# x in four contiguous blocks, thirteen fillers ahead of the first product, the first tile's scores in plain float32, and new first orders on every engine

### What does this kernel compute?

```python
theta, phi, g = conv1x1(x, theta_w, theta_b), conv1x1(x, phi_w, phi_b), conv1x1(x, g_w, g_b)
scores = einsum('bcn,bcm->bnm', theta, phi)          # 1024 x 1024 for each image
y = einsum('bnm,bcm->bnc', softmax(scores), g).reshape(B, C, H, W)
x = (1 - w) * x + w * conv1x1(y, wz_w, wz_b)

q, k, v = Wq x + bq, Wk x + bk, Wv x + bv            # 16, 16 and 128 channels
att = softmax(q^T k / 4)
out = gamma * (v att^T)
return Wf concat(out, x) + bf
```

### What was edited?

The host lays x out as four contiguous blocks of 256 positions in device memory, and each of the four loads reads one of them. On TensorE thirteen fillers instead of eight stand ahead of A; the three between the bias product `tb` and theta 0 go to behind theta 0; the product `ub` moves from behind theta 0 to behind the first part of tile 1, and its result to another bank; the other four fillers go. The scores of tile 0 are made first and as one float32 matmul for each part, from a float32 theta (`theta_full`, a new ScalarE step `thf`) and x as loaded, with theta 1 behind the first part; tile 1 keeps its three float32r matmuls and follows, with the g products between its parts. ScalarE takes exp0 0 ahead of theta 2 and 3, and the VectorE list changes to match. From tile 2 on the lists are nearly as before.

```diff
@@ -31,7 +31,6 @@
 SHIFT_ROW = 2 * CK
 CHUNKS = 4
 G_COLS = P + 1
-X_CUTS = (0, PAIR, HALF, HALF + PAIR, N)
 TURNED = 1
 PE_ORDER = (
-    "warm 8, A, tb, warm 3, theta 0, ub, warm 3, s0x 0 0, s0x 1 0, warm 1, s0x 0 1, s0x 0 2, s0x 0 3, s0x 1 1, g 0, "
-    "s0x 1 2, s0x 1 3, theta 1, theta 2, g 1, theta 3, g 2, s0 2 0, s0 2 1, turn 0 0, turn 0 1, g 3, s0 3 0, s0 3 1, "
-    "turn 1 0, turn 1 1, s0 4 0, s0 4 1, turn 2 0, pv0 0 0, pv0 0 1, pv0 0 2, turn 2 1, pv0 0 3, turn 3 0, s0 5 0, "
...
+    "warm 13, A, tb, theta 0, warm 3, s0x 0 0, theta 1, s0x 0 1, s0x 0 2, s0x 0 3, g 0, s0x 1 0, ub, s0x 1 1, s0x 1 "
+    "2, g 1, s0x 1 3, theta 2, theta 3, s0 2 0, g 2, turn 0 0, s0 2 1, turn 0 1, g 3, s0 3 0, s0 3 1, turn 1 0, turn "
+    "1 1, s0 4 0, s0 4 1, turn 2 0, pv0 0 0, pv0 0 1, pv0 0 2, turn 2 1, pv0 0 3, turn 3 0, s0 5 0, s0 5 1, yT 0, "
...
 ACT_ORDER = (
-    "x 0, thh 0, x 1, x 2, x 3, gh 0, thh 1, thh 2, exp0 0, thh 3, gh 1, gh 2, exp0 1, hi 0 0, hi 0 1, gh 3, exp0 2, "
...
+    "x 0, thf, thh 0, x 1, x 2, x 3, gh 0, thh 1, exp0 0, gh 1, thh 2, thh 3, exp0 1, gh 2, hi 0 0, hi 0 1, gh 3, "
+    "exp0 2, hi 1 0, hi 1 1, hi 2 0, exp0 3, hi 2 1, hi 3 0, take 0, exp0 4, hi 3 1, yh 0, exp0 5, hi 4 0, hi 4 1, "
...
 DVE_ORDER = (
-    "a, wu, hb 0, xl 0, thl 0, hb 1, xl 1, xl 2, xl 3, max0 0, u 0, bias 0, gl 0, thl 1, max0 1, bias 1, thl 2, thl "
-    "3, u 1, gl 1, gs, wzf, u 2, gl 2, max0 2, lo 0 0, bias 2, lo 0 1, u 3, inv 0, max0 3, lo 1 0, gl 3, lo 1 1, "
+    "a, xl 0, hb 0, thl 0, xl 1, xl 2, wu, xl 3, max0 0, hb 1, u 0, gl 0, bias 0, thl 1, max0 1, gs, bias 1, thl 2, "
+    "thl 3, u 1, wzf, gl 1, u 2, gl 2, max0 2, lo 0 0, bias 2, lo 0 1, u 3, inv 0, max0 3, lo 1 0, gl 3, lo 1 1, "
     "wqk, bias 3, max0 4, lo 2 0, bias 4, lo 2 1, lo 3 0, max0 5, inv 1, bias 5, lo 3 1, yl 0, max0 6, lo 4 0, bias "
     "6, zd 0, inv 2, lo 4 1, max0 7, bias 7, lo 5 0, lo 5 1, zl 0, setupd, lo 6 0, inv 3, yl 1, lo 6 1, lo 7 0, k 0, "
     "q 0, zd 1, lo 7 1, yl 2, zl 1, zd 2, zl 2, k 1, q 1, yl 3, vl 0, k 2, q 2, zd 3, k 3, q 3, zl 3, max1 0, max1 "
@@ -148,6 +147,7 @@
         x_raw = sb("x_raw", [P, N])
         x_hi, x_lo = sb("x_hi", [P, N], f32r), sb("x_lo", [P, N], f32r)
         theta_hi, theta_lo = sb("theta_hi", [P, N], f32r), sb("theta_lo", [P, N], f32r)
+        theta_full = sb("theta_full", [P, P])
         head_loaded, rest_loaded, w_g_loaded = sem("head_loaded"), sem("rest_loaded"), sem("w_g_loaded")
-        x_loaded = [sem(f"x_loaded_{c}") for c in range(len(X_CUTS) - 1)]
+        x_loaded = [sem(f"x_loaded_{c}") for c in range(PAIRS)]
         ident_ready, ones_ready = sem("ident_ready"), sem("ones_ready")
         warm_zeroed, shift_zeroed = sem("warm_zeroed"), sem("shift_zeroed")
@@ -188,6 +188,7 @@
         head_bias_made, head_bias_ready = sem("head_bias_made"), sem("head_bias_ready")
         x_hi_ready, x_lo_ready = sem("x_hi_ready"), sem("x_lo_ready")
         theta_made, theta_hi_ready, theta_ready = sem("theta_made"), sem("theta_hi_ready"), sem("theta_ready")
+        theta_full_ready = sem("theta_full_ready")
         wu_ready = sem("wu_ready")
         g_made, g_hi_ready, g_ready, u_ready = sem("g_made"), sem("g_hi_ready"), sem("g_ready"), sem("u_ready")
         setup_made, setup_drained = sem("setup_made"), sem("setup_drained")
@@ -224,9 +225,6 @@
         def pair(p):
             return slice(p * PAIR, (p + 1) * PAIR)
-        def x_part(c):
-            return slice(X_CUTS[c], X_CUTS[c + 1])
-
         def theta_bank(p):
             return trans[:, p % 2, 0:PAIR]
@@ -281,7 +279,7 @@
         def _(sp):
             sp.dma_start(head[:, :], w_head).then_inc(head_loaded, 16)
             for c, loaded in enumerate(x_loaded):
-                sp.dma_start(x_raw[:, x_part(c)], x_tiles[:, x_part(c)]).then_inc(loaded, 16)
+                sp.dma_start(x_raw[:, pair(c)], x_tiles[c]).then_inc(loaded, 16)
             sp.dma_start(wg[:, 0:P], w_g).then_inc(w_g_loaded, 16)
             sp.dma_start(rest[:, :], w_rest).then_inc(rest_loaded, 16)
             sp.dma_start(residual[:, :], x_image).then_inc(image_loaded, 16)
@@ -340,8 +338,9 @@
             def u_bias():
-                pe.wait_ge(head_bias_ready, 1)
-                nc.tensor.matmul(accum[:, 1:2], head[:, B_THETA:B_THETA + 1].broadcast_to([P, P]),
+                pe.wait_ge(a_ready, 1)
+                pe.wait_ge(wu_ready, 1)
+                nc.tensor.matmul(misc[:, 1:2], head[:, B_THETA:B_THETA + 1].broadcast_to([P, P]),
                                  head[:, B_PHI:B_PHI + 1], start=True, stop=True).then_inc(head_bias_made, 1)
             def take_bank(group):
@@ -369,8 +368,7 @@
                 else:
                     pe.wait_ge(w_g_loaded, 16)
                     pe.wait_ge(wu_ready, 1)
-                    pe.wait_ge(a_ready, 1)
-                    pe.wait_ge(head_bias_ready, 2)
+                    pe.wait_ge(head_bias_ready, p + 1)
                 pe.wait_ge(x_loaded[p], 16)
                 for i in range(2):
                     last = nc.tensor.matmul(g_bank(p)[:, i, :], x_raw[:, tile(2 * p + i)], wg[:, :], start=True, stop=True)
@@ -381,7 +379,7 @@
                 if h == 0 and k >= 2:
                     pe.wait_ge(probs_ready, k - 1)
                 pe.wait_ge(theta_ready, k // 2 + 1)
-                pe.wait_ge(x_lo_ready, len(x_loaded))
+                pe.wait_ge(x_lo_ready, PAIRS)
                 last = three(scores[:, k % 2, half(h)], theta_hi[:, tile(k)], theta_lo[:, tile(k)],
                              x_hi[:, half(h)], x_lo[:, half(h)])
                 if h == 1:
@@ -389,10 +387,15 @@
             def s0_by_part(k, c):
-                pe.wait_ge(theta_ready, 1)
-                pe.wait_ge(x_lo_ready, c + 1)
-                last = three(scores[:, k, x_part(c)], theta_hi[:, tile(k)], theta_lo[:, tile(k)], x_hi[:, x_part(c)], x_lo[:, x_part(c)])
-                if c == len(x_loaded) - 1:
+                if k == 0:
+                    pe.wait_ge(theta_full_ready, 1)
+                    pe.wait_ge(x_loaded[c], 16)
+                    last = nc.tensor.matmul(scores[:, 0, pair(c)], theta_full[:, :], x_raw[:, pair(c)], start=True, stop=True)
+                else:
+                    pe.wait_ge(theta_ready, 1)
+                    pe.wait_ge(x_lo_ready, c + 1)
+                    last = three(scores[:, k, pair(c)], theta_hi[:, tile(k)], theta_lo[:, tile(k)], x_hi[:, pair(c)], x_lo[:, pair(c)])
+                if c == PAIRS - 1:
                     last.then_inc(scores_ready, 1)
             def turn(k, bank):
@@ -559,7 +562,14 @@
             def x_split(c):
                 act.wait_ge(x_loaded[c], 16)
-                nc.scalar.activation(x_hi[:, x_part(c)], x_raw[:, x_part(c)], ACT.Copy).then_inc(x_hi_ready, 1)
+                nc.scalar.activation(x_hi[:, pair(c)], x_raw[:, pair(c)], ACT.Copy).then_inc(x_hi_ready, 1)
+
+            def theta_whole():
+
+                act.wait_ge(theta_made, 1)
+                act.wait_ge(head_bias_ready, 1)
+                nc.scalar.activation(theta_full[:, :], theta_bank(0)[:, 0:P], ACT.Identity,
+                                     bias=head_bias[:, 0:1]).then_inc(theta_full_ready, 1)
             def theta(p):
                 act.wait_ge(theta_made, p + 1)
@@ -657,7 +667,7 @@
                 act.wait_ge(setup_drained, 3)
                 nc.scalar.activation(o_sb[:, pair(b)], result1(b), ACT.Identity, bias=f_bias[:, :]).then_inc(accum_drained, 1)
-            run(ACT_ORDER, {"x": x_split, "thh": theta, "gh": g, "exp0": exp0,
+            run(ACT_ORDER, {"x": x_split, "thf": theta_whole, "thh": theta, "gh": g, "exp0": exp0,
                             "hi": turned_hi, "take": take_y, "yh": y, "zh": z, "low": qk, "vh": v, "exp1": exp1, "log": log, "row": row,
                             "le": late_exp, "lh": late_hi, "fc": f_and_inverse, "out": result})
@@ -669,12 +679,12 @@
             def x_split(c):
                 dve.wait_ge(x_hi_ready, c + 1)
-                at = x_part(c)
+                at = pair(c)
                 nc.vector.tensor_tensor(x_lo[:, at], x_raw[:, at], f(x_hi[:, at]), ALU.subtract).then_inc(x_lo_ready, 1)
             def head_biases(n):
                 dve.wait_ge(head_bias_made, n + 1)
-                nc.vector.tensor_copy(head_bias[:, n:n + 1], accum[:, n:n + 1]).then_inc(head_bias_ready, 1)
+                nc.vector.tensor_copy(head_bias[:, n:n + 1], (accum, misc)[n][:, n:n + 1]).then_inc(head_bias_ready, 1)
             def scores_weight():
                 dve.wait_ge(a_made, 1)
@@ -909,7 +919,7 @@
     images = a(x).reshape(CORES, C, N)
-    tiles = images.reshape(CORES, C, P, KT).transpose(0, 1, 3, 2).reshape(CORES, C, N)
+    tiles = images.reshape(CORES, C, P, KT).transpose(0, 1, 3, 2).reshape(CORES, C, PAIRS, PAIR).transpose(0, 2, 1, 3)
     f1, f2 = a(L1_conv_Wf)[:, :C], a(L1_conv_Wf)[:, C:]
     qk = np.zeros((P, 3), np.float32)
```

### What does the profiler show before the change?

How to read it: one execution, slowest core, us unless ns; L and a number is a source line. 1 busy time by engine, 2 the same in 40 slices (tenths; PEclk the granted TensorE clock), 3 DMA queues, 4 the chain that set the end, 5 groups by cost and what they waited for, 6 DMA issues and landing times.

```text
span 81.1 us, 1599 instructions; the slowest of 8 cores (78.5 to 81.1 us)
## 1 busy us (share of the span) xinstructions
PE 75.3 (93%) x522; PEld 69.0 (85%) x522; DVE 62.0 (77%) x134; ACT 55.3 (68%) x118; POOL 18.6 (23%) x43
## 2 busy tenths in 40 slices
PE   4989998999999999999999999959999999999960
PEld 4968997896799889899999999939879989799950
DVE  1126157999999799897789489999996999779800
ACT  4226016995647997696855485299999999989620
POOL 5920100049989700003700000000020230300000
PEclk9999999999999999999999999999999999999999
DMA  1798400000000000000000000000000000030011
GB/s 17 152 224 209 193 24 0 0 0 0 8 0 4 0 0 0 0 4 8 0 0 0 0 0 8 0 0 0 0 0 0 0 0 8 0 129 0 0 65 65
DMA packets 1734, 2.27 MB, mean 28 GB/s; under 512 B 192, under 2 KB 1472, under 8 KB 1728
## 3 DMA queue, kind: packets, MB, share of 16 engines
q1 hardware_dynamic: 1728, 2.18, 10.0%
HBM read 1.66 MB, written 0.52 MB: 27 GB/s over the span
## 4 chain that ended last, share of the span: by engine, by line
PE 55%; issue 26%; DVE 5%; DMA 5%; POOL 4%; ACT 1%; SPq 0%; DVEq 0%; POOLq 0%
PE scores L299 6%; PE trans L408 6%; PE scores L301 5%; PE scores L300 5%; DMA x_raw<-x_tiles_dram 5%; PE trans L519 4%; PE trans L364 3%; PE misc L545 2%; PE misc L547 2%; PE misc L546 2%; PE accum L545 2%; PE accum L547 2%; PE accum L546 2%; PE accum L418 2%; PE accum L419 2%
## 5 line engine op out<-in xcount | busy, mean ns | idle before, releaser
L721 DVE TENSOR_TENSOR pt_lo<-trans,pt_hi 128x512 fp32r<-128x512 f32 x20 | 13.5, 684 | 1.3 <-ACT pt_hi L586 1.2
L586 ACT ACTIVATE pt_hi<-trans 128x512 fp32r<-128x512 f32 x20 | 11.5, 597 | 3.5 <-PE trans L408 3.1
L706 DVE TENSOR_REDUCE neg_max<-scores 128x1 f32<-128x1024 f32 x8 | 9.7, 1218 | 3.1 <-PE scores L301 2.9
L408 PE MATMUL trans<-ident,probs 128*128 128x128 f32 x80 | 11.3, 274 | 0.1
L408 PEld LDWEIGHTS trans<-ident,probs 128*128 128x128 f32 x80 | 9.0, 141 | 1.7 <-issue 1.0
L578 ACT ACTIVATE probs<-scores,exp_bias 128x1024 f32<-128x1024 f32 x8 | 9.0, 1121 | 2.0 <-DVE exp_bias L712 2.0
L762 DVE TENSOR_REDUCE neg_max<-scores 128x1 f32<-128x1024 f32 x8 | 9.6, 1215 | 0.6 <-PE scores L493 0.6
L418 PE MATMUL accum<-pt_hi,g_hi 128*128 128x256 f32 x32 | 9.7, 303 | 0.0
L420 PE MATMUL accum<-pt_hi,g_lo 128*128 128x256 f32 x32 | 9.0, 282 | 0.0
L419 PE MATMUL accum<-pt_lo,g_hi 128*128 128x256 f32 x32 | 9.0, 282 | 0.0
L299 PE MATMUL scores<-x_hi,theta_hi 128*128 128x512 f32 (+1 forms) x20 | 8.2, 412 | 0.0
(11 more groups left out here) (200 smaller groups left out, 202.9 us busy)
## 6 DMA issues: line engine op xcount, KB each, us to landing
x_raw<-x_tiles_dram SPq DMA_DIRECT2D x4, 128.0 KB, 3.6
residual<-x_image_dram SPq DMA_DIRECT2D x1, 512.0 KB, 7.0
out_dram<-o_sb SPq DMA_DIRECT2D x4, 128.0 KB, 1.8
rest<-w_rest_dram SPq DMA_DIRECT2D x1, 404.0 KB, 6.2
head<-w_head_dram SPq DMA_DIRECT2D x1, 129.0 KB, 2.1
wg<-w_g_dram SPq DMA_DIRECT2D x1, 64.0 KB, 3.2
```

The costliest lines, as they stand in the source:

```text
L408: last = nc.tensor.transpose(trans[:, bank, tile(n)], probs[:, k % 2, tile(4 * bank + n)], ident[:, :])
L586: nc.scalar.activation(pt_hi[:, p % 2, 4 * bank:4 * bank + 4, tile(i)], trans[:, bank, :].rearrange("p (n q) -> p n q", n=4), ACT.Copy).th ...
L706: nc.vector.tensor_reduce(neg_max[:, k:k + 1], scores[:, k % 2, :], AX.X, ALU.max, negate=True).then_inc(max_ready, 1)
L721: nc.vector.tensor_tensor(pt_lo[at], trans[:, bank, :].rearrange("p (n q) -> p n q", n=4), f(pt_hi[at]), ALU.subtract).then_inc(pt_lo_read ...
```

### What were the times without the change?

| | |
|---|---|
| device time, median of three runs | 82.95 us |
| device time of the profiled execution | 83.21 us |
| its span on the slowest core (core 6) | 81.1 us |
| TensorE matmul busy, share of the span | 75.3 us, 93% |
| VectorE / ScalarE busy | 62.0 us / 55.3 us |
| loads of x: four of 128 KB, median from issue to landing | 3.6 us |

### What was expected?

TensorE was taken to bound the kernel, its clock differing between cores. A first maximum 1.8 us sooner and 0.3 us behind it made about -2.1 us at best; with 0.3 allowed for late cores, 81.1 us, range 80.4 to 82.7.

### Did it help?

The edit saved 2.7% of the run time.

The changed kernel takes 81.15 us, median of 81.09, 81.10, 81.15, 82.91 and 82.97; the kernel before, beside it, 83.06 (82.94 to 83.75). The ratio is 0.973 (95% interval 0.968 to 0.978), so the change makes it 2.7% faster (2.2 to 3.2). The times lie in two groups, 81.1 and 82.9, and the profiled execution is one of the upper group (82.97): in it one core, and only one, ran as long as before.

A forecast was written before the change was run, and what follows sets the result against it.

The forecast's parts named there:

- thirteen unbroken fillers: TensorE ahead of A: filled without a break to about 3.8 us, clock up by about 7 us on the last core.
- The first maximum on the last core: End of tile 0's scores: four float32 parts and theta 1 end at about 9.1 us, 1.8 us sooner.
- A, the product of the weights: TensorE behind the fillers: A starts up to 0.9 us later, counted against the gain.
- theta 0 starts at 5.00 (forecast 5.05): TensorE ahead of the scores: theta 0 cannot start before about 5.05 us.
- scores at 6.68 (6.7): Tile 0 on TensorE: scores start at about 6.7 us instead of 7.36, since no lo part is awaited.
- Behind the first maximum: TensorE up to the third tile's scores: 3.6 us of work where it took 4.0; 0.3 us counted as gain.
- The fear that float32 matmuls count less towards the rise: Tile 0 and theta in float32: clock stays low past 12 us, time about 84 us; slower overall had chance 0.11.
- They cost about what was said: Tile 0's scores: float32 costs 0.45 us against 3 x 0.12, under 0.4 us for four parts.
- the 0.3 us set aside for cores whose clock still rises late: Start of the kernel on late cores: 0.3 us allowed against about 2.1 us of gain at best.
- 0.8 us of near-idle time ahead of theta 0: TensorE ahead of theta 0: if this gap holds the rise back to 11 us, only 0.3 us stays, 82.6 us.
- The 2.1 us of gain: Whole kernel: 1.8 us up to the first maximum and 0.3 behind it, about -2.1 us at best.

The follow-up runs named there:

- the third chip: Chip on which the changed kernel, it with x in rows of 1024 positions, and it with two more fillers ahead of theta 0 took 87.95, 88.03 and 87.94 us.
- the strided form: Changed kernel with x in device memory in rows of 1024 positions again, 1 KB pieces 4 KB apart; 82.86 us, ratio 0.988, and 88.03 us when repeated.
- the three changed forms: Changed kernel unaltered, with x in rows of 1024 positions, and with two more fillers between tb and theta 0, on one chip: 87.95, 88.03 and 87.94 us.

### Why was the prediction right?

The prediction was that most of the time lies in when TensorE's clock goes from 1.2 to 2.4 GHz. Before the change, core 7's clock was up at about 4.5 us, its first row maximum started at 8.55 us and its span was 78.5 us; core 6's went up only at about 10.4, the maximum started at 10.97 and the span was 81.1. The prediction expected thirteen unbroken fillers to bring that rise forward on all cores, for 81.1 us (80.4 to 82.7). The measured time is 81.15 us against 83.06, ratio 0.973 (0.968 to 0.978). The mechanism held; one step was wrong in form, one part was left out, and the last tenths of the number are luck, as told below.

**The main cause is the earlier rise of the clock, and the five added fillers alone bring 2.0 us.** In the profile of the changed kernel seven of eight cores have their first scores at 2.4 GHz (0.70 us for a part, against 1.22), and first maxima start at 8.52 to 9.15 us. With eight fillers in the changed kernel none of the eight does, the maxima start at 9.32 to 10.35, and the time is 82.34 us on a chip where the kernel before took 83.96. With thirteen in the kernel before and nothing else changed, it takes 81.99 us there, 2.0 less (ratio 0.977), and all eight cores have their first scores at 2.4 GHz. The shares don't add up: the fillers alone give 2.0 us and everything else alone 1.6, while both together give 2.7%, which would be 2.3 us there (an estimate, as the changed kernel was not timed on that chip). Both act on the same stretch ahead of the first maximum.

That is the place where the page "TensorE: Matmul & The Clock Gate" of the Trainium skill bears on this case: its section on the HAM clock gate says that the hardware looks at TensorE's activity in intervals that run freely and don't begin with the kernel, so that the moment of the rise depends on how the two lie. The traces agree: cores 5 and 7 of the changed kernel start the same matmuls at the same times up to 6.67 us, and one has just gone to 2.4 GHz by then while the other is still at 1.2 after 8.5 us. The page also puts the cost of the ramp under 1% of a typical kernel; here it made 2.6 us of 81 between the cores, 3%, and the measurement decides.

**The first maximum on the last core was forecast at 9.1 us; it is 9.15 on the last of the seven cores that rose early.** On the eighth, core 7, it is 11.10. The terms: A, the product of the weights, starts 1.06 us later than before on core 6's time (3.98 against 2.92), where up to 0.9 was said; theta 0 starts at 5.00 (forecast 5.05), scores at 6.68 (6.7).

**Behind the first maximum 0.3 us was forecast, from a shorter way to the third tile's scores.** Maximum to end went from 70.1 to 69.8 us. The way to the third tile's scores itself became 0.6 shorter (3.99 to 3.37); half of that is lost again further on.

**The fear that float32 matmuls count less towards the rise did not come true.** On core 7 of the changed kernel TensorE runs nothing but plain float32 products from 6.67 us on, and the clock goes up within them: theta 1 is two instructions that take 8.54 - 7.69 = 0.85 us at the lower level, so the six instructions of the last three parts would take 2.55 us up to the next start; they take 10.89 - 8.54 = 2.35, and the g products behind them (0.61 us, as on core 5) are at the upper level. That rules out a clock that stays low past 12 us; whether such products count as much as the others was not tested. They cost about what was said: with tile 0's scores as three float32r matmuls again they start 0.6 us later, end 0.3 later, and the time is 81.40 us, ratio 0.973 as for the changed kernel.

**One step was wrong in its form: the 0.3 us set aside for cores whose clock still rises late.** The prediction asked whether 0.8 us of near-idle time ahead of theta 0 would hold the rise back, and answered with a mean. It is not a small loss on each execution but a whole one on some: five spans in 64 stayed above 80 us, in five executions of ten. As the slowest of eight cores sets the time, that makes an execution some 1.8 us longer: three of the five show it (82.88, 82.91 and 82.97 us against 81.1), and in the other two a lower granted clock on other cores hides it. So the 2.7% is the gain of an execution without a late core; one with a late core gains 0.1 to 0.2 us on the median before, 83.06. With that stretch filled by two more fillers no span in 22 stayed so long, too few to call the stretch the cause. The kernel before with thirteen fillers, which has three in that stretch, had none in 36, which points the same way but differs in more than the stretch.

**That the number matched to 0.1 us is in part luck.** The 2.1 us of gain was worked out on core 6 of an execution of 83.21 us, whose span was 81.1, and then taken off the median, 82.95. Measured, the longest span of an execution without a late core is 78.9 to 79.0, 2.1 us shorter as worked out, and the time 81.09 to 81.15. Taken off the median without the allowance, 2.1 us would have given 80.85; the 0.3 allowed for late cores, a loss that these executions don't have, happened to make up for the 0.26 between the two starting points.

**One part of the change was left out altogether: the layout of x.** With x in rows of 1024 positions again and all else changed, the kernel took 82.86 us, ratio 0.988 against 0.973, and over two chips 22 spans of 72 stayed above 80 us, one or more in every one of twelve executions; with blocks it was 5 of 64, in five executions of ten. In the profiles, the first split of x, which waits for the first block and nothing else, starts later than 4.9 us in 8 of 32 cores with rows (up to 5.78) and in 2 of 40 with blocks, over the profiles of all kernels timed. That theta 0 then waits is shown for a core that started it at 5.29 us, with 0.45 of idle time that the load ended. But three of the four late cores in the profiles of the form in rows started theta 0 at 5.00 like the others, so how the layout makes late rises more frequent stays open. Nor do rows bring late rises in every kernel: the kernel before with thirteen fillers has x in rows, and none of its 36 spans was late. So x in blocks is the second cause, shown by how often a core rises late and not by a mechanism: half the executions stay out of the upper group, where with rows none did. On a core that rises early it matters little; the worst one seen with rows started theta 0 at 5.89 us and had a span of 79.4.

### What carries over to other kernels?

Where a kernel starts at TensorE's lower clock, compare cores before anything else: equal programs whose spans differ by what a first stage took show when each clock rose, and the slowest core pays the latest rise. Fillers are nearly free while the engine waits for its first data: here five more of them delayed the product of the weights by 1.1 us, and the time of an otherwise unchanged kernel still fell by 2.0. In the changed kernel theta 0, which needs x as well, started at 5.00 us at the latest, against 5.08 on the slowest core before. Whether they must also leave no idle stretch up to the real work is a hint of these runs and not shown. And a time that falls into two groups is to be read as a count of executions in which one core of eight was late, not as a mean.

### What was not expected of the hardware?

- Loads of four 128 KB blocks with contiguous source arrive more evenly than the same loads with 1 KB pieces 4 KB apart: the first block was split at 3.26 to 5.09 us (40 cores of five profiles) against 3.48 to 5.78 (32 cores of four).
- On the third chip, pairs of cores (0 and 1, 2 and 3, 4 and 5, 6 and 7) ran at a mean granted clock of 0.833 to 0.838. The page of core 4 of the strided form there shows when:

```profile
PEclk9999988888888888888888888888888888888887
```

From about 11 us on the granted clock is 0.81, and the span is 85.9 us. The section of the page "TensorE: Matmul & The Clock Gate" of the Trainium skill on the clock gate describes such a level, 13/16, for a whole die under dense load on three or more of its cores. The level agrees; the die does not, as here it came by pairs, in several executions with the other pair of the die at 1.000. The eleven executions of the kernel before on that chip had no such core, 19 of the 20 of the three changed forms had. Why is not known: nothing here tested it. In the other timings the changed kernel and its forms had it in none of 18 executions, and the kernel before with thirteen fillers in one of five.
